# A gated two-layer cross-attention and expert network on one core: an output chain moved forward by two attention steps

## The chip, the cores and the metric

One core of a Trainium2 chip runs the whole program in one launch. The metric is the device time of an execution in microseconds; three runs of the kernel before gave 273.18, 275.67 and 277.38, median 275.67. The core has five engines that work side by side, each through its own instructions in the order in which they are written: TensorE (PE, with its weight loads PEld), VectorE (DVE), ScalarE (ACT), GpSimd (POOL) and SyncE (SP), which only starts DMAs here. They wait for each other through semaphores.

## The reference

The input `x` is 8 batches of 128 rows by 128 numbers; `ctx` has the same shape. Four layers follow each other, each added to `x` with a gate tanh(g): (1) a windowed attention with one head, (2) a feed-forward layer with two routed and one shared expert, (3) a cross-attention, (4) a layer with 16 experts. The change lies in (3) and (4):

```
xn, cn = LN(x), LN(ctx)                     # with scale and bias
q = xn @ Wq ; k, v = split(cn @ Wkv)        # 16 heads of 64
k, v = concat(null_k, k), concat(null_v, v) # one extra key and value for all heads
out = softmax(q*scale @ k.T) @ v @ Wo
x   = x + tanh(g) * (LN(out) * s + b)

xf = LN(x)
p  = softmax(xf @ gate_w.T)                 # 16 experts in 4 groups of 4
keep the 2 groups with the largest sums of their 2 best (p + gate_b)
w  = p of the 2 best experts in the kept groups, else 0
x  = x + tanh(g) * (sum_e w_e*(silu(xf@We1_e+be1)*(xf@We3_e+be3)@We2_e+be2_e) + shared expert)
```

## The kernel before, in words

The 8 batches form two groups of 4; a tile of a group is 128 x 512 numbers (128 x 4 batches x 128), one PSUM bank in fp32. Matrices that have to be exact are products of three matmuls (`product`, L473 to L476), high parts and low parts apart. Nothing plans the work: the order on each engine is that of five hand-written loops, and a step must stand at fitting places in all of them.

**The attention** has `STEPS` = 16 steps: step s is group s // 8 and head pair s % 8. In turn k of the loop (L853 on TensorE, L1104 on ScalarE, L1483 on VectorE, L447 on GpSimd) several steps are in work at once:
- TensorE: `scores(k)` (L677) into two of four banks 0 to 3; `attend(k-3)` (L702), probabilities times values into bank 6; one or two `second_unit`s (L730), the keys `k_n` or values `v_n` that group 1 will need, into bank 5; `turn_probs(k-2, 0)` (L694), a transpose of the first head's probabilities into bank 4; `project(k-4)` (L717), times Wo, added up in bank 7; `query(k+1)` (L671) into bank 5; `turn_probs(k-2, 1)`.
- ScalarE: `probabilities(k-1)` (L1051), an exponent for the null key (`pz`, L1056) and eight for the scores; `attended_out(k-3)` (L1045); `query_out(k+1)` (L1034).
- VectorE: `sums(k-2)` (L1347), the reciprocal sums, which release GpSimd; `shift(k)` (L1334): two reduces for the maxima, their minimum with the null score (`nm`, L1343) and the difference `d0` (L1344) that `pz` is made from; the unit's copy (`second_out`, L1362); the two `probs_copy` (L1356), bank 4 to SBUF, between which TensorE refills the bank.
- GpSimd: `normalise(k-2)` (L417), probabilities times reciprocal sums, 128 x 512 for either head; `null_prob` (L438); in turns 4 to 9 also the low parts of expert weights (`low`, L378).

Bank 5 is shared: every user stands in the list `MISC` (L39 to L49), and TensorE fills it for the next only when the one before has been read (`misc`, L620).

**Group 0's output and gate chain** runs beside group 1's steps. After project 7, `turn_null(0)` (L738, turn 10) and `add_null(0)` (L745, end of turn 11) complete bank 7. VectorE copies it to `z` (`output_copy`, L1374, turn 12), takes its statistics (`output_spread`, end of turn 12; `spread` is L1153), scales it (`output_scaled`, turn 13; `scaled` is L1166). GpSimd makes the reciprocal root (`power`, L352), multiplies by the gain (L423) and adds the residual (L427). Statistics and scaling of the new rows follow in turns 14 and 15, their transpose (`moe_rows`, L754) in turn 15, the gate's logits (`moe_logits`, L761) in 16. The gate itself, some 35 small operations on VectorE (L1405 to L1447), runs in one piece in turn 17, behind the last copies.

**The end.** The loop runs on to turn 19 for the last attend, project and null steps. `moe_weights` (L768) transposes the gate's weights; ScalarE copies them twice and VectorE makes their low part (L1075, L1449). Then follow 18 units m, 9 for each group: `moe_up` (L775) two products, `silu` (L1068), `moe_spread_weights` (L785, "spread": a row's weight of this expert on all partitions), `gated` (L1454: two VectorE operations), `moe_down` (L795). Spread m waits for gated product m-1. Group 1's output chain, in the same steps as group 0's, stands between these units on VectorE.

SyncE's DMAs are all issued early except the three stores at the end (L334), which wait for the final sums.

Of the kernel before, what the change touches and what calls it, by code (L numbers as in the profile page):

```python
# [6 lines left out]
GB = 4  # L7
# [25 lines left out]
AHEAD = 2  # L33
ROWS_1, NULL_1 = 3, 5
UNITS = {**{k: [("k", k)] for k in range(6)}, **{k: [("v", k - 6)] for k in range(6, 13)},
         13: [("k", 6), ("v", 7)], 14: [("k", 7)]}


def misc_order():  # L39
    order = ["q0", "ns_0", "q1", "k_0", "k_1", "q2"]  # L40
    for k in range(AHEAD, STEPS):
        order += [f"{kind}_{n}" for kind, n in UNITS.get(k, [])]
        if k + 1 < STEPS:
            order.append(f"q{k + 1}")
        order += {ROWS_1: ["x2_1"], NULL_1: ["ns_1"], 10: ["p0_0"], 15: ["x3_0"]}.get(k, [])
    return order + ["lg_0", "p0_1", "cT_0", "x3_1", "lg_1", "cT_1"]
# [12 lines left out]
def gated_layers(nc, x, ctx_in, ctxT_in, wredT_in, cols_in, rows_in, w1_in, w2_in, wqT_in, wkT_in,  # L59
# [6 lines left out]
    with ExitStack() as stack:  # L66
# [180 lines left out]
        s_full, d0_ready, exp_done = sem("s_full"), sem("d0_ready"), sem("exp_done")  # L247
        pz_ready, p0n_ready = sem("pz_ready"), sem("p0n_ready")
# [91 lines left out]
        def _(pool):  # L340
# [82 lines left out]
            def output_gain(g):  # L423
                pool.wait_ge(o_norm, g + 1)
                pool.tensor_tensor(z[g], z[g], rep(st[:, :], GB), op=ALU.mult).then_inc(xb_ready, 1)

            def output_add(g):  # L427
                pool.wait_ge(xb_ready, NG + g + 1)
                pool.tensor_tensor(xr[:, GRP[g], :], z[g], xb[g][:, :, :],
                                   op=ALU.add).then_inc(x3_ready, 1)  # L430

# [4 lines left out]
            attention_input(0)  # L436

# [8 lines left out]

            for k in range(AHEAD, STEPS + 2):  # L447
                normalise(k - 2)
                null_prob(k - 2)
# [3 lines left out]
                if k in (12, 14):  # L453
                    power()
                if k == 13:
                    output_gain(0)
                    output_add(0)
# [14 lines left out]
        def _(pe):  # L472
# [244 lines left out]
            def project(s):  # L717
# [6 lines left out]
                for b in range(GB):  # L724
                    batch = slice(b * P, (b + 1) * P)
                    mm = pe.matmul(bank[7][:, batch], oT[s % 2][:, batch], wo[:, hp, :],  # L726
                                   start=(hp == b == 0), stop=False, skip_group_check=True)
# [17 lines left out]
            def add_null(g):  # L745
                pe.wait_ge(misc_read, misc_uses(f"p0_{g}"))
                for b in range(GB):
                    batch = slice(b * P, (b + 1) * P)
                    mm = pe.matmul(bank[7][:, batch], p0T[:, batch], nw[:, :], start=False, stop=True,
                                   skip_group_check=True)  # L750
                mm.then_inc(o_full, 1)
# [55 lines left out]
            def moe_bias(g):  # L807
                for b in range(GB):
# [44 lines left out]
            for k in range(AHEAD, STEPS + 4):  # L853
                if k < STEPS:
                    scores(k)
                if 3 <= k < STEPS + 3:
# [54 lines left out]
        def _(act):  # L911
# [192 lines left out]
            for k in range(AHEAD, STEPS + 4):  # L1104
                if 1 <= k <= STEPS:
                    probabilities(k - 1)
                if 3 <= k < STEPS + 3:
# [514 lines left out]
```

## Time and profile before

| | |
|---|---|
| runs, us | 273.18, 275.67, 277.38 |
| profiled execution, us | 273.95, of which the span of the trace is 272.2 |
| TensorE busy | 235.8 us (87%), weight loads 183.8 |
| VectorE busy | 172.2 us (63%) |
| ScalarE busy | 131.4 us (48%) |
| GpSimd busy | 77.9 us (29%) |
| mean granted clock of TensorE | 0.981 |
| chain that ended last | TensorE 66%, VectorE 19%, ScalarE 6%, GpSimd 4%, issue 3%, DMA 1% |

Busy time is the union of an engine's instructions; the chain is followed back from the last instruction, at each step to what released it. The granted clock is 1 at 2.4 GHz and 0.5 at 1.2 GHz. A releaser in brackets is inferred from semaphores.

### The profile page before, as it was taken

Reading aid. Unit: us, or ns where it says so; the run is one execution under the profiler, and the core shown is the slowest. Engines: PE = TensorE matmul, PEld = TensorE weight load, DVE = VectorE, ACT = ScalarE, POOL = GpSimd, SP = SyncE. Lnnn points to the kernel's source line nnn. Section 1 sums busy time; section 2 is a strip of 40 time slices with the busy share of each in tenths; the row PEclk is TensorE's granted clock in tenths of the full one; section 3 lists DMA queues with packets and bytes.
Section 4 is the critical chain, followed back from the end, with each engine's and each line's share of the span. In section 5 each row is a group of like instructions: output and inputs, shape, how many; then the busy total and the mean of one; then the engine's idle time right before and its main releaser. Section 6 shows DMA issues by size and latency. Waiting matters only on the chain.

```text
span 272.2 us, 4842 instructions
## 1 busy us (share of the span) xinstructions
PE 235.8 (87%) x1694; PEld 183.8 (68%) x1694; DVE 172.2 (63%) x496; ACT 131.4 (48%) x427; POOL 77.9 (29%) x104
## 2 busy tenths in 40 slices
PE   2877999999999977989999898877677589988995
PEld 0554587778988655767777675555566378866884
DVE  2888884234414785657777767498438677696563
ACT  2386854444646465657777555145514212633220
POOL 4224734001300431435555333164430052000000
PEclk9999999999999997999999999799999979999999
DMA  6950002000004000000000000000000000000101
GB/s 244 364 238 0 2 1 89 0 0 2 0 0 165 12 1 4 0 2 0 2 0 4 0 4 0 0 2 0 1 2 1 0 0 2 0 1 2 39 0 41
DMA packets 3084, 8.36 MB, mean 31 GB/s; under 512 B 610, under 2 KB 1012, under 8 KB 3060
## 3 DMA queue, kind: packets, MB, share of 16 engines
q1 hardware_dynamic: 2772, 7.72, 7.7%
q10 hardware_dynamic: 288, 0.33, 0.3%
q8 instruction: 14, 0.23, 0.3%
q14 instruction: 10, 0.08, 0.1%
HBM read 7.52 MB, written 0.52 MB: 30 GB/s over the span
## 4 chain that ended last, share of the span: by engine, by line
PE 66%; DVE 19%; ACT 6%; POOL 4%; issue 3%; DMA 1%; DVEq 0%; ACTq 0%; POOLq 0%
PE bank L645 8%; PE bank L544 6%; PE bank L474 6%; PE bank L476 6%; PE bank L475 5%; PE bank L690 5%; PE bank L699 5%; PE bank L726 4%; PE bank L802 4%; PE bank L713 3%; PE bank L540 3%; DVE xh L1172 2%; DVE stats L1157 2%; ACT ctx L1064 1%; DVE kT L1461 1%
## 5 line engine op out<-in xcount | busy, mean ns | idle before, releaser
L913 ACT ACTIVATE tiles<-bank 128x512 f32<-128x512 f32 x34 | 20.8, 612 | 44.8 <-PE bank L476 37.0
L1360 DVE COPY turned_raw<-bank 128x512 f32<-128x512 f32 x32 | 22.0, 686 | 24.7 <-PE bank L699 24.6
L357 POOL TENSOR_TENSOR rstd<-ve,mhalf 128x4 f32<-128x4 f32 x12 | 12.2, 1019 | 59.3 <-DVE ve L1162 59.2
L474 PE MATMUL bank<-turned,ups 128*128 128x512 f32 x60 | 28.4, 473 | 0.0
L645 PEld LDWEIGHTS bank<-w,tiles 128*128 128x128 f32 x192 | 24.4, 191 | 5.4 <-issue 4.5
L1072 ACT ACTIVATE kT<-bank,cols 128x512 f32<-128x512 f32 x18 | 12.3, 686 | 32.4 <-PE bank L476 32.4
L1019 ACT ACTIVATE tiles<-bank,cols 128x512 f32<-128x512 f32 x24 | 16.5, 687 | 22.9 <-PE bank L476 22.6
L420 POOL TENSOR_TENSOR ctx<-ctx,rr 128x512 f32<-128x512 f32 x16 | 16.3, 1039 | 32.8 <-DVE rr L1354 32.8
L645 PE MATMUL bank<-w,tiles 128*128 128x128 f32 x192 | 25.5, 277 | 0.0
L475 PE MATMUL bank<-turned,ups 128*128 128x512 f32 x60 | 23.7, 396 | 0.0
L476 PE MATMUL bank<-turned,ups 128*128 128x512 f32 x60 | 23.7, 395 | 0.0
L1064 ACT ACTIVATE ctx<-bank,nm 128x128 f32<-128x128 f32 x64 | 22.4, 382 | 1.0 <-PE bank L699 1.0
L1064 ACT ACTIVATE tiles<-bank,nm 128x128 f32<-128x128 f32 x64 | 22.4, 380 | 0.0
L544 PE MATMUL bank<-wvc,cnT 128*128 128x512 f32 x32 | 18.1, 649 | 2.4 <-DVE kT L1365 2.4
L802 PEld LDWEIGHTS bank<-late,kT 128*128 128x128 f32 x144 | 19.4, 199 | 1.1
L713 PE MATMUL bank<-turned_raw,v 128*64 128x128 f32 x256 | 17.8, 282 | 2.4 <-DVE turned_raw L1360 2.4
L420 POOL TENSOR_TENSOR tiles<-tiles,rr 128x512 f32<-128x512 f32 x16 | 16.3, 1038 | 11.6 <-DVE rr L1354 11.6
L1461 DVE SCALAR_TENSOR_TENSOR kT<-bank,cols,kT 128x512 f32<-128x512 f32 x18 | 13.5, 749 | 9.5 <-ACT kT L1072 9.4
L802 PE MATMUL bank<-late,kT 128*128 128x128 f32 x144 | 19.5, 283 | 0.0
L690 PE MATMUL bank<-kT,tiles 64*128 64x128 f32 x256 | 18.8, 289 | 0.4 <-ACT tiles L913 0.4
L690 PEld LDWEIGHTS bank<-kT,tiles 64*128 64x128 f32 x256 | 16.9, 196 | 2.9 <-ACT tiles L913 2.7
L379 POOL TENSOR_TENSOR ups<-ups_raw,ups 128x384 fp32r<-128x384 f32 (+1 forms) x9 | 10.3, 1139 | 28.1 <-ACT ups L913 28.1
(215 smaller groups left out, 513.1 us busy)
## 6 DMA issues: line engine op xcount, KB each, us to landing
ups_raw<-in_we SPq DMA_DIRECT2D x2, 576.0 KB, 4.6
ups_raw<-in_w SPq DMA_DIRECT2D x1, 768.0 KB, 9.4
w<-in_w SPq DMA_DIRECT2D x1, 768.0 KB, 11.7
late<-in_we SPq DMA_DIRECT2D x1, 576.0 KB, 3.7
xr<-in_x SPq DMA_DIRECT2D x2, 256.0 KB, 3.5
ctx<-in_ctx SPq DMA_DIRECT2D x1, 512.0 KB, 5.9
late<-in_wkT SPq DMA_DIRECT2D x1, 512.0 KB, 6.7
ups_raw<-in_wvT SPq DMA_DIRECT2D x1, 512.0 KB, 10.1
```

Of the source, the lines that this page charges most:

```text
L420: pool.tensor_tensor(pr[s % 2][r], pr[s % 2][r], bc(rr[:, s % 2, 4 * r:4 * r + 4], P), op=ALU.mult).then_inc(pn_ready, 1)
L474: pe.matmul(dst, a[0], b[0], start=start, stop=False, skip_group_check=True)
L475: pe.matmul(dst, a[0], b[1], start=False, stop=False, skip_group_check=True)
L476: return pe.matmul(dst, a[1], b[0], start=False, stop=stop, skip_group_check=True)
L544: return pe.matmul(bank[k][:, :], cnT[:, (g * GB + b) * P:(g * GB + b + 1) * P], wvc[:, 4 * half:4 * half + 4, :], start=True, stop=True)
L645: mm = pe.matmul(bank[6 + g][:, b * P:(b + 1) * P], hraw[u % 4][:, b * P:(b + 1) * P], w2[:, (j + 8) % 12, :], start=(j == b == 0), stop=( ...
L690: mm = pe.matmul(bank[2 * (s % 2) + r][:, batch], qT[s % 2][half, batch], kT[half, hp, batch], start=False, stop=True, skip_group_check=True)
L713: mm = pe.matmul(bank[6][half, batch], v[:, b, hp, half], pT[s % 2][r][:, batch], start=True, stop=True)
L802: mm = pe.matmul(bank[6 + g][:, b * P:(b + 1) * P], graw[m % 3][:, b * P:(b + 1) * P], we2[:, (n + 8) % 9, :], start=(n == b == 0), stop=( ...
L913: return act.activation(dst, src, ACT.Copy, **kw)
L1064: act.activation(pr[s % 2][r][:, b, :], b4(2 * (s % 2) + r)[:, b, :], ACT.Exp, bias=nm[:, s % 2, i:i + 1], accum_out=rs[:, s % 2, i:i + 1] ...
L1360: dve.tensor_copy(pT[s % 2][r], bank[4][:, :]).then_inc(pT_sb, 1)
```

## The change

Group 0's output chain moves ahead by one to two turns and the logits with it: `add_null(0)` stands before query 12 in turn 11, output copy and statistics at the end of turn 11, scaling in 12, statistics and scaling of the new rows in 13, transpose in 14, logits in 15. The gate's parts stand in turns 15 to 17 between the copies of the probabilities, its last part behind the loop. In the output's scaling VectorE takes over the gain and the addition from GpSimd. The difference `d0` moves from VectorE to GpSimd, behind `normalise`. The copies of the units of turns 2, 3 and 11 to 14 move from VectorE to ScalarE. The loop ends two turns earlier; the last steps are written out in a new order, and group 1's chain starts one unit later on VectorE. In the gate's weights ScalarE makes the high part straight from the bank, VectorE the low part too, and a plain copy for the bias matmul follows behind.

```diff
+UNITS_ACT = (2, 3, 11, 12, 13, 14)
...
-        order += {ROWS_1: ["x2_1"], NULL_1: ["ns_1"], 10: ["p0_0"], 15: ["x3_0"]}.get(k, [])
-    return order + ["lg_0", "p0_1", "cT_0", "x3_1", "lg_1", "cT_1"]
+        order += {ROWS_1: ["x2_1"], NULL_1: ["ns_1"], 10: ["p0_0"], 14: ["x3_0"], 15: ["lg_0"]}.get(k, [])
+    return order + ["p0_1", "cT_0", "x3_1", "lg_1", "cT_1"]
# GpSimd
-            def output_gain(g):
-                pool.wait_ge(o_norm, g + 1)
-                pool.tensor_tensor(z[g], z[g], rep(st[:, :], GB), op=ALU.mult).then_inc(xb_ready, 1)
-
-            def output_add(g):
-                pool.wait_ge(xb_ready, NG + g + 1)
-                pool.tensor_tensor(xr[:, GRP[g], :], z[g], xb[g][:, :, :],
-                                   op=ALU.add).then_inc(x3_ready, 1)
...
+            def null_difference(s):
+                pool.wait_ge(nm_ready, s + 1)
+                if s >= 2:
+                    pool.wait_ge(pz_ready, s - 1)
+                pool.tensor_tensor(two(d0[:, s % 2, :]), two(nm[:, s % 2, :]), by_head(ns0, s),
+                                   op=ALU.subtract).then_inc(d0_ready, 1)
+            for s in range(AHEAD):
+                null_difference(s)
             for k in range(AHEAD, STEPS + 2):
                 normalise(k - 2)
+                if k < STEPS:
+                    null_difference(k)
                 null_prob(k - 2)
...
-                if k in (12, 14):
+                if k in (11, 13):
                     power()
-                if k == 13:
-                    output_gain(0)
-                    output_add(0)
...
-                if k == 16:
-                    moe_bias_rows(0)
+            moe_bias_rows(0)
             power()
-            output_gain(1)
-            output_add(1)
             power()
             moe_bias_rows(1)
 # TensorE
             def moe_bias(g):
+                pe.wait_ge(misc_read, misc_uses(f"cT_{g}"))
...
                 if k >= 4:
                     project(k - 4)
+                if k == PAIRS + 3:
+                    add_null(0)
                 if k + 1 < STEPS:
                     query(k + 1)
...
+                if k == 10:
+                    turn_null(0)
+                if k == 14:
+                    moe_rows(0)
                 if k == 15:
-                    moe_rows(0)
+                    moe_logits(0)
+                if k >= 2:
+                    turn_probs(k - 2, 1)
                 if k == 16:
-                    moe_logits(0)
-                if k in (10, 18):
-                    turn_null(k // 18)
-                if k == 17:
                     pe.wait_ge(we_lo, 6)
                     pe.wait_ge(exp_done, 8 * (STEPS - 1))
                     moe_up(0)
-                if k == 18:
+                if k == 17:
                     pe.wait_ge(exp_done, 8 * STEPS)
                     moe_up(1)
-                if 2 <= k < STEPS + 2:
-                    turn_probs(k - 2, 1)
-                if k in (11, 19):
-                    add_null(k // 19)
+            project(STEPS - 2)
+            turn_null(1)
+            attend(STEPS - 1)
+            add_null(1)
             moe_weights(0)
+            project(STEPS - 1)
 # ScalarE
             def high_part(g):
                 act.wait_ge(misc_full, misc_uses(f"cT_{g}"))
+                copy(cTs[g][0:EXPERTS, :], bank[5][0:EXPERTS, :]).then_inc(chi_ready, 1)
+            def combine_copy(g):
+                act.wait_ge(c_ready, g + 1)
                 copy(cTf[g][:, :], bank[5][0:EXPERTS, :]).then_inc(misc_read, 1)
-                act.wait_ge(misc_read, misc_uses(f"cT_{g}"))
-                copy(cTs[g][0:EXPERTS, :], cTf[g][:, :]).then_inc(chi_ready, 1)
+            def second_out(kind, n):
+                act.wait_ge(misc_full, misc_uses(f"{kind}_{n}"))
+                if kind == "k":
+                    copy(kT[:, n, :], bank[5][:, :]).then_inc(misc_read, 1)
+                else:
+                    half, b = divmod(n, GB)
+                    copy(v[:, b, 4 * half:4 * half + 4, :], b4(5)).then_inc(misc_read, 1)
...
                     attended_out(k - 3)
+                if k in UNITS_ACT:
+                    for kind, n in UNITS[k]:
+                        second_out(kind, n)
                 if k + 1 < STEPS:
                     query_out(k + 1)
...
-                if k == 18:
-                    silu(0)
+                if k >= 16:
+                    silu(k - 16)
...
-            silu(1)
+            attended_out(STEPS - 1)
             high_part(0)
+            combine_copy(0)
 # VectorE
                 if s >= 2:
                     dve.wait_ge(exp_done, 8 * (s - 1))
+                    dve.wait_ge(d0_ready, s - 1)
...
-                link(dve.tensor_tensor(two(nm[:, s % 2, :]), two(nmx[:, s % 2, :]), by_head(ns0, s), op=ALU.min))
-                dve.tensor_tensor(two(d0[:, s % 2, :]), two(nm[:, s % 2, :]), by_head(ns0, s),
-                                  op=ALU.subtract).then_inc(d0_ready, 1)
+                dve.tensor_tensor(two(nm[:, s % 2, :]), two(nmx[:, s % 2, :]), by_head(ns0, s),
+                                  op=ALU.min).then_inc(nm_ready, 1)
...
             def output_spread(g):
-                dve.wait_ge(*((o_full, 2) if g else (o_read, 1)))
+                dve.wait_ge(*((out_done, STEPS) if g else (o_read, 1)))
...
             def output_scaled(g):
-                scaled(output_of(g), lambda b: z[g][:, b, :], (o_norm, 1))
+                src, k = output_of(g), norms[1] % 2
+                norms[1] += 1
+                for b in range(GB):
+                    last = dve.scalar_tensor_tensor(z[g][:, b, :], src(b), mv[:, k, b, 0:1], st[:, :],
+                                                    op0=ALU.subtract, op1=ALU.mult)
+                last.then_inc(o_norm, 1)
+                dve.wait_ge(o_norm, g + 1)
+                dve.wait_ge(rstd_ready, norms[1])
+                dve.wait_ge(xb_ready, g + 1)
+                for b in range(GB):
+                    last = dve.scalar_tensor_tensor(xr[:, g * GB + b, :], z[g][:, b, :], rstd[:, k, b:b + 1],
+                                                    xb[g][:, b, :], op0=ALU.mult, op1=ALU.add)
+                last.then_inc(x3_ready, 1)
...
-                dve.tensor_tensor(cTs[g][32:32 + EXPERTS, :], cTf[g][:, :],
+                dve.tensor_tensor(cTs[g][32:32 + EXPERTS, :], bank[5][0:EXPERTS, :],
 
...
-            for k in range(AHEAD, STEPS + 3):
-                if k < STEPS + 2:
+            for k in range(AHEAD, STEPS + 2):
+                if 2 <= k < STEPS + 1:
                     sums(k - 2)
                 if k == 2:
                     mlp_output(1)
                 if k < STEPS:
                     shift(k)
-                if k == 12:
-                    output_copy()
-                for kind, n in UNITS.get(k, []):
-                    second_out(kind, n)
+                if k == 13:
+                    moe_spread(0)
+                if k not in UNITS_ACT:
+                    for kind, n in UNITS.get(k, []):
+                        second_out(kind, n)
+                if k == 16:
+                    gate_probs(0)
+                if k >= 2:
+                    probs_copy(k - 2, 0)
+                if k == 10:
+                    null_probs(0)
                 if k == 15:
-                    moe_scaled(0)
-                if 2 <= k < STEPS + 2:
-                    probs_copy(k - 2, 0)
-                if k in (10, 18):
-                    null_probs(k // 18)
-                if 2 <= k < STEPS + 2:
+                    gate_start(0)
+                if k == 16:
+                    gate_pairs(0)
+                if k == 17:
+                    gate_lower(0)
+                if k >= 2:
                     probs_copy(k - 2, 1)
+                if k == 14:
+                    moe_rows(0)
                 if k == 2:
                     attention_norm(1)
                 if k == ROWS_1:
                     attention_rows(1)
+                if k == 11:
+                    output_copy()
+                    output_spread(0)
                 if k == 12:
-                    output_spread(0)
+                    output_scaled(0)
                 if k == 13:
-                    output_scaled(0)
-                if k == 14:
-                    moe_spread(0)
-                if k == 15:
-                    moe_rows(0)
+                    moe_scaled(0)
                 if k == 16:
-                    gate_start(0)
-                if k == 17:
-                    gate_probs(0)
-                    gate_pairs(0)
+                    sums(STEPS - 1)
                     gate_groups(0)
-                    gate_lower(0)
-                    gate_experts(0)
+            null_probs(1)
+            gate_experts(0)
             gated(0)
             low_part(0)
-            output_spread(1)
             for m in range(1, 18):
                 gated(m)
                 if m == 1:
+                    output_spread(1)
+                if m == 2:
                     output_scaled(1)
-                if m == 2:
                     moe_spread(1)
                 if m == 3:
                     moe_scaled(1)
```

## Rows read from the trace of the kernel before

**Rows 1.** Stretches: length; busy PE, PEld, DVE, ACT, POOL; granted clock; DMA

```profile
139.40:145.40 6.00, 6.00 (x58) 4.61 (x57) 4.55 (x9) 4.41 (x21) 3.16 (x4) 1.00 0.00 0
92.40:109.80 17.40, 13.71 (x113) 9.73 (x114) 12.84 (x35) 11.73 (x54) 6.48 (x9) 0.90 0.01 2
159.50:225.80 66.30, 50.10 (x396) 38.91 (x395) 44.59 (x149) 25.69 (x100) 23.54 (x27) 0.95 0.00 1
```

**Rows 2.** Timeline of TensorE, step 10: start us, us, line, operation, [idle before <-releaser]

```profile
145.36 0.39 PE L683 MATMUL bank<-maskb,first 64*128 64x512 bf16 x2
...
146.77 1.09 PE L713 MATMUL bank<-turned_raw,v 128*64 128x128 f32 x16
147.79 1.13 PE L544 MATMUL bank<-wvc,cnT 128*128 128x512 f32 x2
148.76 0.60 PE L699 MATMUL bank<-ident,ctx 128*128 128x128 f32 x4
```

**Rows 3.** Timeline of TensorE, later waits

```profile
171.43 2.07 PE L544 MATMUL bank<-wvc,cnT 128*128 128x512 f32 x2 [2.43 <-DVE kT L1365]
...
181.96 0.66 PE L699 MATMUL bank<-ident,ctx 128*128 128x128 f32 x4 [2.02 <-POOL ctx L420]
...
215.69 0.50 PE L792 MATMUL bank<-cTs,selr 128*128 128x512 f32 x1 [0.66 <-DVE cTs L1451]
218.78 0.77 PE L792 MATMUL bank<-cTs,selr 128*128 128x512 f32 x1 [2.58 <-DVE kT L1467]
...
225.79 0.47 PE L792 MATMUL bank<-cTs,selr 128*128 128x512 f32 x1 [0.18 <-DVE kT L1467]
```

**Rows 4.** Timeline of TensorE, queries 3 and 4

```profile
97.28 0.50 PE L474 MATMUL bank<-turned,wqc 128*128 128x512 f32 x1 [1.50 <-DVE kT L1365]
...
103.75 0.50 PE L474 MATMUL bank<-turned,wqc 128*128 128x512 f32 x1 [1.14 <-DVE kT L1365]
```

**Rows 5.** Timeline of ScalarE, steps 2 and 3

```profile
92.97 0.20 ACT L1056 ACTIVATE pz<-d 128x8 f32<-128x8 f32 x1
...
98.77 0.20 ACT L1056 ACTIVATE pz<-d 128x8 f32<-128x8 f32 x1
...
101.61 0.64 ACT L913 ACTIVATE tiles<-bank 128x512 f32<-128x512 f32 x1
```

**Rows 6.** Timeline of VectorE, end of step 12 and step 13

```profile
166.16 0.86 DVE L1157 BATCH_NORM_STATS2 stats<-cn 128x6 f32<-128x128 f32 x4
...
169.25 0.53 DVE L1343 TENSOR_TENSOR nm<-nmx,ns 128x8 f32<-128x8 f32 x1
169.81 0.96 DVE L1344 TENSOR_TENSOR d<-nm,ns 128x8 f32<-128x8 f32 x1
```

**Rows 7.** Timeline of GpSimd, step 13

```profile
167.72 1.02 POOL L357 TENSOR_TENSOR rstd<-ve,mhalf 128x4 f32<-128x4 f32 x1 [5.95 <-DVE ve L1162]
168.71 2.04 POOL L420 TENSOR_TENSOR tiles<-tiles,rr 128x512 f32<-128x512 f32 x2
170.70 0.21 POOL L439 TENSOR_TENSOR p0n<-pz,rr 128x8 f32<-128x8 f32 x1
```

**Rows 8.** Timeline of VectorE, four products, and four scalings out of PSUM

```profile
22.36 1.13 DVE L1219 SCALAR_TENSOR_TENSOR xr<-bank,rr,xr 128x128 f32<-128x128 f32 x4 [0.74 <-PE bank L508]
...
218.55 1.36 DVE L1172 TENSOR_SCALAR cn<-bank,mv,rstd 128x128 f32<-128x128 f32 x4
```

**Rows 9.** Timeline of VectorE, gate of group 0 and gated product 3

```profile
209.66 0.44 DVE L1398 MAX8 top<-msp 128x8 f32<-128x24 f32 x4
...
211.22 0.67 DVE L1372 COPY ctxT<-bank 16x512 f32<-16x512 f32 x1
...
224.10 0.75 DVE L1461 SCALAR_TENSOR_TENSOR kT<-bank,cols,kT 128x512 f32<-128x512 f32 x1
```

**Rows 10.** Timeline of TensorE, two spreads one unit apart

```profile
251.93 0.39 PE L792 MATMUL bank<-cTs,selr 128*128 128x512 f32 x1
...
254.45 0.40 PE L792 MATMUL bank<-cTs,selr 128*128 128x512 f32 x1
```

More of the change, by code:

```diff
@@ L247, in gated_layers @@
         s_full, d0_ready, exp_done = sem("s_full"), sem("d0_ready"), sem("exp_done")
+        nm_ready = sem("nm_ready")
         pz_ready, p0n_ready = sem("pz_ready"), sem("p0n_ready")
@@ L726, in project @@
                     mm = pe.matmul(bank[7][:, batch], oT[s % 2][:, batch], wo[:, hp, :],
-                                   start=(hp == b == 0), stop=False, skip_group_check=True)
+                                   start=(hp == b == 0), stop=(s == STEPS - 1), skip_group_check=True)
                 mm.then_inc(out_done, 1)
@@ L748, in add_null @@
                     batch = slice(b * P, (b + 1) * P)
-                    mm = pe.matmul(bank[7][:, batch], p0T[:, batch], nw[:, :], start=False, stop=True,
+                    mm = pe.matmul(bank[7][:, batch], p0T[:, batch], nw[:, :], start=False, stop=(g == 0),
                                    skip_group_check=True)
-                mm.then_inc(o_full, 1)
+                if g == 0:
+                    mm.then_inc(o_full, 1)
             def moe_rows(g):
@@ L852, in _ @@
             query(2)
-            for k in range(AHEAD, STEPS + 4):
+            for k in range(AHEAD, STEPS + 2):
                 if k < STEPS:
                     scores(k)
-                if 3 <= k < STEPS + 3:
+                if k >= 3:
                     attend(k - 3)
@@ L1103, in _ @@
             query_out(2)
-            for k in range(AHEAD, STEPS + 4):
+            for k in range(AHEAD, STEPS + 2):
                 if 1 <= k <= STEPS:
                     probabilities(k - 1)
-                if 3 <= k < STEPS + 3:
+                if k >= 3:
                     attended_out(k - 3)
+                if k in UNITS_ACT:
+                    for kind, n in UNITS[k]:
+                        second_out(kind, n)
                 if k + 1 < STEPS:
@@ L1114, in _ @@
                     null_score_copy(1)
-                if k == 15:
+                if k == 14:
                     act.wait_ge(misc_full, misc_uses("x3_0"))
                     copy(x3T[0][0], bank[5][:, :]).then_inc(x3_hi, 1)
-                if k == 16:
+                if k == 15:
                     act.wait_ge(misc_read, misc_uses("lg_0"))
                     act.activation(ex[:, :, :], sh[:, :, :], ACT.Exp).then_inc(ex_ready, 1)
-                if k == 18:
-                    silu(0)
+                if k >= 16:
+                    silu(k - 16)
                 if 4 <= k < 10:
@@ L1139, in _ @@
                     high_part(1)
+                    combine_copy(1)
         @block.vector
@@ L1482, in _ @@
                 second_out("k", s)
-            for k in range(AHEAD, STEPS + 3):
-                if k < STEPS + 2:
+            for k in range(AHEAD, STEPS + 2):
+                if 2 <= k < STEPS + 1:
                     sums(k - 2)
@@ L1489, in _ @@
                     shift(k)
-                if k == 12:
-                    output_copy()
-                for kind, n in UNITS.get(k, []):
-                    second_out(kind, n)
-                if k == 15:
-                    moe_scaled(0)
-                if 2 <= k < STEPS + 2:
-                    probs_copy(k - 2, 0)
-                if k in (10, 18):
-                    null_probs(k // 18)
-                if 2 <= k < STEPS + 2:
+                if k == 13:
[9 more added lines that the diff above has]
+                    null_probs(0)
+                if k == 15:
+                    gate_start(0)
[3 more added lines that the diff above has]
+                    gate_lower(0)
+                if k >= 2:
                     probs_copy(k - 2, 1)
+                if k == 14:
+                    moe_rows(0)
                 if k == 2:
```

1 line of the change is left out of this document (removed).

## The prediction

> **What bounds the kernel now.** I read the stretches first. In a plain attention step TensorE is busy for all 6.00 us of 6.00, at full clock [rows 1]; in such steps (6 to 9) nothing that frees another engine can help. From the start of step 12 to the fourth spread of the expert stage it is busy 50.1 of 66.3 us at a mean granted clock of 0.95 [rows 1]: 16.2 us idle, and 0.05 x 66.3 = 3.3 us lost to the lower clock. Nearly 20 us lie in that stretch. The early stretch around steps 2 and 3 has 3.7 us idle, and a clock of 0.90 over 17.4 us, 1.7 us more [rows 1].
>
> Then one step on TensorE, by the starts of its pieces [rows 2]: scores 1.41 us, attend 1.02, unit 0.97, and 2.6 for first turn, project, query and second turn (about 0.5, 0.8, 0.8, 0.5). Last the long waits [rows 3]: at 171.43, 2.43 us for VectorE's copy of unit k_6; at 181.96, 2.02 us for GpSimd's normalise; at 218.78, 2.58 us for a gated product on VectorE. Behind the first and third the matmuls run slow (the pair at 171.43 takes 2.07 us; the unit of a plain step is through in 0.97): two falls to half clock, 1.7 us each of the 3.3. Behind the 2.02 us no fall shows.
>
> **Part one, steps 2 and 3.** Before, queries 3 and 4 wait 1.50 and 1.14 us for k copies behind the shift on VectorE [rows 4]. These copies go to ScalarE, which needs 101.61 - 98.77 = 2.84 us from a null exponent to the next copy [rows 5]. In step 2 its exponents begin at 92.97 [rows 5], so the copy (0.6) runs 95.8 to 96.4, and query 3 starts 0.8 us sooner. In step 3 the copy stands behind exponents and attended copy, and ends 3.9 us after the exponents' start, near 101.9; query 4 starts at 102.0 instead of 103.75: 1.75 sooner in all. With some 1.8 us idle in place of 3.7 I let the clock hold: its 1.7 us come back, less 0.5 because step 4 still waits for its own copy on VectorE. **Gain 2.9 us**; bounds 1.2 (the fall stays) and 3.5. Behind the new waits on ScalarE stand only the query's copy and the next exponents, which can't start before anyway.
>
> **Part two, the null difference.** VectorE loses a 128x8 subtraction a step, as long as 0.96 us when GpSimd is busy beside it [rows 6]. GpSimd gains one like its null product, 0.21 us [rows 7]. It waits there for the minimum, behind a normalise of 2.04 us; the null product, the power and the low parts are queued behind it. A held minimum ends with GpSimd's running instruction (169.78; the first half of the normalise begun at 168.71 is then done) [rows 6, 7], so the difference follows at once. ScalarE wants it in the next step; after scores (1.4) and some 2.3 us of shift, 2.3 us of slack are left. Cost and gain zero in steps 4 to 10: TensorE bounds them. The shift's new wait, on the difference two steps back, is long met.
>
> **Part three, steps 11 to 15**, on the old clock (part one shifts all of it).
> - Step 11 only changes its order; step 12 starts at 159.5 as before.
> - Step 12: before it lets the normalise go, VectorE now makes the output copy and the output's statistics. From such statistics to the normalise, with GpSimd's power between, are 168.71 - 166.16 = 2.55 us [rows 6, 7]. With two copies (0.68 each [rows 9]) and half a normalise (1.02), the first turn comes 4.9 us into the step. TensorE is there after 1.41 + 1.02 + 0.97 = 3.4: **a new wait of 1.6**. Step 13 begins at 167.2.
> - Step 13: two sets of four products replace scale, gain and add: 2 x 1.13 us by the nearest row, the same operation with one input in PSUM [rows 8]. The two units hide them. The k_6 copy on ScalarE comes 2.84 + 0.6 + 0.6 = 4.1 us into the step, so v_7 waits 0.8 instead of 2.43. The next statistics (1.5) hold one probability copy back: 0.5. No fall of the clock. Step 14 begins at 175.6.
> - Step 14: no 2.02 wait, but the rows' turn comes straight behind query 15 and waits for that query's copy, 0.8 (0.64 [rows 5], and the query's last columns). Step 15 begins at 182.9.
> - Step 15 takes the logits (1.3 us of TensorE, from step 16), and waits 0.4 for a normalise and 0.9 at its end, because a probability copy stands behind the gate's start. Attend 13 begins at 189.8.
>
> **Part four, steps 16, 17 and the end.** One loop turn goes. A unit's up part is 1.4 us (a whole unit 2.52 [rows 10], less spread and down, 1.1). Either step is attend, turn, project, turn, up: 4.2. Then project, null turn, attend, null product, gate turn, project, up: 6.0. Waits: 0.9 and 0.4 for normalise and copies, 0.4 before the gate's turn, since the expert half of the gate (211.22 - 209.66 = 1.6 us [rows 9]) follows the null copy. The first spread starts at 189.8 + 14.4 + 1.7 = 206.0, before at 215.69 [rows 3]: **9.7 us sooner**. Of two ScalarE copies in the gate's chain one goes; for group 0 that is in this figure, for group 1 it is 0.6 more. The copy for the bias now waits for VectorE's low part, and behind it a silu that has time.
>
> **Part five, what the last steps' new order costs.** Group 1's statistics now stand behind gated product 1: the second spread waits 1.1 instead of 2.58. But scale (1.36 + 1.13 [rows 8]) and the next statistics (1.5) now lie together between gated 2 and 3: 4.0 us of VectorE in one piece. TensorE has little over 2 us to do until then, and a gated product takes 1.7 from its start to the spread's [rows 3, 9]. **A new wait of 3.0**; the fourth spread starts at 215.7, before at 225.79 [rows 3]: 10.1 sooner. That wait is longer than either that lowered the clock: 1.7 us more. From there TensorE bounds as before. No DMA is moved.
>
> **The sum.** -2.9 - 10.1 + 1.7 - 0.6 = -11.9 us. The profiled execution took 273.95 us (its span 272.2 and 1.75 around it), which gives 262.1. The median shown, 275.67, is 1.7 above that execution; on its scale 263.8. I say **264.0**. Two terms are badly known: the gate pieces beside GpSimd, between no hold (-0.5) and both normalises in full (+4); and the clock, between no fall in the last part (-1.7) and two more (+3.4).
>
> **A rule against it.** The gate used to run while GpSimd was idle; now its pieces lie between copies while normalise runs. Rows show what that does to a small operation with two tensors in SBUF: 0.96 us, until GpSimd's instruction ends [rows 6]. I count two such holds in step 16, half a microsecond on TensorE.
> The Trainium skill (GPSIMD Engine Reference, Key points) has GpSimd share its SBUF interfaces with VectorE, and names as contending not only operations with two SBUF inputs but also those in a two-port mode. For the first kind [rows 6] agree; by the second the gate's small copies and compares in steps 16 and 17 would be held too, which is rival (a).
>
> **The rivals.** (a) *Most gate pieces are held.* They lie beside two normalises of 2.04 us; a hold there delays a probability copy and so a turn. Some 3 of these 4 us reach TensorE: 267. For it, the 0.96; against it, much of the gate has one input. Chance 0.22. (b) *The clock stays up at the fourth spread*: 262. The falls at 2.43 and 2.58 speak against it, the fuller steps ahead of it for it. Chance 0.16. (c) *The waits come back where the old ones were*, within 2%: the holds of (a), the early fall stays (1.7), one more fall in steps 12 to 17 (1.7), the wait of step 12 doubled (1.6): 264 + 8 = 272. Chance 0.14. (d) *Slower: the difference comes too late from GpSimd.* Behind normalise and low parts it would hold the exponents and stretch every step. It decides from 2.3 us behind the minimum; 1.3 us beyond that in 14 steps is 18 us, and 282. Against it, GpSimd is busy 3.2 of 6.0 us in a plain step [rows 1], and the low parts are queued behind the difference. Chance 0.03. The forecast has 0.42; 0.03 is left for what I don't see.
>
> **Range and chances.** Forecast, (a) and (b) hold 0.80. With the bounds above, and two microseconds of difference between runs, they reach from 259.5 to 270. Two per cent, 5.5 us, is about what a measurement of this kernel can tell from no change. Faster by more: 0.42 + 0.22 + 0.16, and part of the unseen: 0.82. Same, mostly (c): 0.15. Slower: 0.03.
>
> **What would show it.** Queries 3 and 4 0.8 and 1.75 us sooner, and full clock at 106 us. One wait of 1.6 us before step 12's first turn, ended by GpSimd. Unit v_7 waiting 0.8 for ScalarE. The first spread near 10 us sooner, counted from step 12. The fourth spread waiting 3 us for a gated product, at half clock behind it. I am wrong if plain steps are longer than 6.0 us, if several gate pieces are near 1 us, or if the first spread comes less than 6 us sooner.

## The result, and the profile after

The changed kernel takes 261.62 us (four runs, 261.38 to 261.75), the kernel before beside it 274.44 (273.18 to 277.38): a ratio of 0.955, 95% interval 0.952 to 0.958. The forecast was 264.0 in a range of 259.5 to 270. The profiled execution took 261.65 us, its span 259.9, so 12.3 us went (forecast 11.9).

Executions of one kernel differ in how often TensorE's clock falls, and their mean granted clock tells it: before ran at 0.956 to 0.994, the changed kernel each time at 0.993. Where less than 2 us matter, runs of equal mean clock are compared below. That is a rough measure: it doesn't say where a fall lay, and seven runs of the kernel before at 0.980 and 0.981, beside experiment 3, took 273.95 to 274.98.

The page's first part, busy time by engine, of the changed kernel:

```profile
PE 233.1 (90%) x1694; PEld 181.6 (70%) x1694; DVE 167.8 (65%) x481; ACT 135.1 (52%) x434; POOL 76.1 (29%) x116
```

Stretches of the changed kernel (columns as in [rows 1]): a plain step, the early stretch, from step 12 to the fourth spread, the piece behind that spread, and from it to the end.

```profile
137.00:142.97 5.97, 5.97 (x59) 4.57 (x57) 4.38 (x9) 4.38 (x22) 3.36 (x5) 1.00 0.00 0
92.40:109.80 17.40, 15.30 (x131) 10.55 (x130) 12.92 (x34) 13.83 (x60) 8.00 (x13) 1.00 0.01 2
156.64:212.57 55.93, 46.96 (x395) 36.27 (x395) 45.01 (x152) 29.07 (x110) 19.25 (x27) 1.00 0.00 1
212.57:216.50 3.93, 3.92 (x18) 3.50 (x19) 2.24 (x6) 0.56 (x1) 1.28 (x1) 0.57 0.02 4
212.57:259.90 47.33, 42.67 (x255) 36.77 (x255) 28.95 (x83) 13.54 (x19) 1.28 (x1) 0.96 0.04 12
```

Beside [rows 1] the long stretch went from 66.3 to 55.9 us, its idle time from 16.2 to 9.0, and its clock is full. The one fall that is left stands behind the fourth spread, at 0.57: from there to the fifth spread it takes 5.89 us (to 218.46), before 4.31. Group 1's first spread waits 0.50 us (at 235.38) instead of 1.16 (at 247.68). So the last row is 0.9 us longer than the 46.41 that the same work took before. A plain step is as long as it was.

TensorE's waits in the changed kernel, in the form of [rows 3, 4]:

```profile
96.38 0.50 PE L472 MATMUL bank<-turned,wqc 128*128 128x512 f32 x1 [0.72 <-ACT kT L918]
...
101.96 0.50 PE L472 MATMUL bank<-turned,wqc 128*128 128x512 f32 x1 [0.25 <-ACT kT L918]
...
156.64 0.39 PE L681 MATMUL bank<-maskb,first 64*128 64x512 bf16 x2
...
161.73 0.66 PE L697 MATMUL bank<-ident,ctx 128*128 128x128 f32 x4 [1.52 <-POOL ctx L422]
...
168.60 1.12 PE L542 MATMUL bank<-wvc,cnT 128*128 128x512 f32 x2 [0.69 <-ACT kT L918]
...
171.97 0.63 PE L697 MATMUL bank<-ident,tiles 128*128 128x128 f32 x4 [0.22 <-DVE turned_raw L1380]
...
178.79 0.66 PE L757 MATMUL bank<-ident,xh 128*128 128x128 f32 x4 [0.69 <-ACT tiles L918]
...
182.69 0.66 PE L697 MATMUL bank<-ident,tiles 128*128 128x128 f32 x4 [0.57 <-POOL tiles L422]
...
186.78 1.09 PE L711 MATMUL bank<-turned_raw,v 128*64 128x128 f32 x16 [0.78 <-DVE turned_raw L1380]
188.21 0.65 PE L697 MATMUL bank<-ident,ctx 128*128 128x128 f32 x4 [0.34 <-POOL ctx L422]
...
190.10 0.63 PE L697 MATMUL bank<-ident,ctx 128*128 128x128 f32 x4 [0.35 <-DVE turned_raw L1380]
...
200.51 0.60 PE L771 MATMUL bank<-ident,comb 128*16 128x128 f32 x4 [0.31 <-DVE comb L1478]
...
203.21 0.40 PE L791 MATMUL bank<-cTs,selr 128*128 128x512 f32 x1
204.48 0.47 PE L791 MATMUL bank<-cTs,selr 128*128 128x512 f32 x1 [0.87 <-DVE kT L1499]
...
212.57 0.76 PE L791 MATMUL bank<-cTs,selr 128*128 128x512 f32 x1 [2.46 <-DVE kT L1499]
```

Four differences add up to the 12.3 us. Step 12 starts 2.8 us sooner (before at 159.47). From there to the first spread it is 46.57 instead of 56.22 us, 9.65 less. From the first spread to the fourth it is 9.36 instead of 10.10, 0.74 less. From the fourth to the end it is 0.92 more.

The second of these is the largest. Its stretch, first before, then after:

```profile
159.47:215.69 56.22, 42.78 (x364) 32.96 (x363) 36.26 (x122) 24.35 (x98) 18.93 (x23) 0.97 0.00 1
156.64:203.21 46.57, 41.04 (x364) 31.97 (x364) 36.49 (x120) 27.27 (x108) 17.23 (x25) 1.00 0.01 2
```

TensorE's idle time went from 13.4 to 5.5 us; the other 1.7 us are busy time, the same instructions at full clock.

### The profile page after: what moved, and what is told of

Read it like the earlier page. It is cut to its first block, busy times and chain, and to the rows that moved or that the text cites. A ratio compares the mean times of both kernels' runs of the same rounds, so it can differ in the third digit from the quotient of the medians.

```text
span 259.9 us, 4863 instructions
## 1 busy us (share of the span) xinstructions
PE 233.1 (90%) x1694; PEld 181.6 (70%) x1694; DVE 167.8 (65%) x481; ACT 135.1 (52%) x434; POOL 76.1 (29%) x116
## 4 chain that ended last, share of the span: by engine, by line
PE 65%; DVE 18%; ACT 7%; issue 5%; POOL 2%; DMA 1%; DVEq 0%; POOLq 0%; ACTq 0%
PE bank L643 8%; PE bank L472 6%; PE bank L474 6%; PE bank L473 6%; PE bank L542 5%; PE bank L697 4%; PE bank L724 4%; PE bank L801 4%; PE bank L688 3%; PE bank L538 3%; PE bank L711 3%; DVE stats L1177 2%; ACT ctx L1069 2%; DVE xh L1192 2%; DVE kT L1499 1%
## 5 line engine op out<-in xcount | busy, mean ns | idle before, releaser
L688 PE MATMUL bank<-kT,tiles 64*128 64x128 f32 x256 | 17.8, 279 | 0.4 <-ACT tiles L918 0.4
L688 PEld LDWEIGHTS bank<-kT,tiles 64*128 64x128 f32 x256 | 16.1, 188 | 2.6 <-ACT tiles L918 2.5
L542 PE MATMUL bank<-wvc,cnT 128*128 128x512 f32 x32 | 17.2, 618 | 0.7 <-ACT kT L918 0.7
```

The lines of the kernel that those rows point to most:

```text
L542: return pe.matmul(bank[k][:, :], cnT[:, (g * GB + b) * P:(g * GB + b + 1) * P], wvc[:, 4 * half:4 * half + 4, :], start=True, stop=True)
L688: mm = pe.matmul(bank[2 * (s % 2) + r][:, batch], qT[s % 2][half, batch], kT[half, hp, batch], start=False, stop=True, skip_group_check=True)
```

## The experiments

**1. The copies of steps 2 and 3 alone undone.**

```diff
-UNITS_ACT = (2, 3, 11, 12, 13, 14)
+UNITS_ACT = (11, 12, 13, 14)
```

> The changed kernel with the copies of the units of steps 2 and 3 back on VectorE. My theory (the waits there and the fall of the clock behind them go together, 2.9 us): 264.5 us, queries 3 and 4 wait near 1.5 and 1.1 us, and the clock is at half from about 106 us for some 3 us. Rival 1 (the clock falls for another reason and stayed up through something else in the change): 263.0, the waits return and the clock does not fall. Rival 2 (the early waits are absorbed later): within 0.5 us of 261.6.

Measured: 262.24 us (262.13 to 262.59), all at clock 0.993, 0.6 more than the change. Queries 3 and 4 waited only 0.70 and 0.94 us for VectorE, with no half clock behind them; query 4 starts 0.57 us later than in the change. The old waits did not come back: my reason for part one fell.

**2. The null difference alone back on VectorE.** In `shift`:

```diff
-  dve.tensor_tensor(nm ...).then_inc(nm_ready, 1)
+  link(dve.tensor_tensor(nm ...))
+  dve.tensor_tensor(d0 ..., op=ALU.subtract).then_inc(d0_ready, 1)
```

> The changed kernel with the null difference back on VectorE. My theory (cost and gain zero where TensorE bounds the step; a held instruction more per step in steps 12 to 15): plain steps stay at 5.97 us; the time is 261.6 to 262.4. Rival (the difference on GpSimd is a main part of the gain because it frees VectorE from a hold of 0.96 us in each step of the forward chain): 263.5 to 265, with longer waits before the second turns of steps 13 to 15.

Measured: 263.87 us (262.14 to 264.51). The six runs lie by their clock: 262.14 and 262.28 at 0.993, 263.8 to 263.9 at 0.986 and 0.987, 264.4 and 264.5 at 0.981. At 0.993 that is 0.6 more than the change. In its trace query 4 starts as early as in the change (101.98), but query 5 waits 0.28 us for the copy of k_4, and step 15 starts 0.66 later (180.47 against 179.81), at full clock up to there. The median lies in the rival's range, but of the longer waits that the rival names only the one of step 13 shows (0.41 for 0.22). Four of the six runs had a lower mean clock than any of the change's; why, no run here shows.

**3. Both undone, and each put alone into the kernel before.** These three settle what experiments 1 and 2 left. The first makes both edits above in the changed kernel.

> The changed kernel with both early parts undone: unit copies of steps 2 and 3 and the null difference back on VectorE. Theory (each of the two parts alone takes out the early loss): queries 3 and 4 wait about 1.5 and 1.1 us for VectorE again, half clock behind them at 103 to 107, time 264.3 to 265.5 and above either single undoing at an equal number of other clock falls. Rival (the parts are worth only the 0.6 us that each showed alone): waits stay below 1 us, no half clock there, at most 263.0.

In the kernel before, the copies alone:

```diff
 # ScalarE, behind attended_out
+if k in (2, 3):
+    for kind, n in UNITS[k]: second_out(kind, n)
 # VectorE
-for kind, n in UNITS.get(k, []): second_out(kind, n)
+if k not in (2, 3):
+    for kind, n in UNITS.get(k, []): second_out(kind, n)
```

> The kernel before with the unit copies of steps 2 and 3 on ScalarE and nothing else. Theory: queries 3 and 4 wait about 0.7 and 0.2 us, no half clock behind them, 2.3 to 3 us faster than before (271.4 to 272.1 beside 274.4). Rival (the early gain needs the difference too): under 1 us.

And the difference alone: `null_difference` in GpSimd's loop behind `normalise(k - 2)`, and in `shift`

```diff
-  link(dve.tensor_tensor(nm ...))
-  dve.tensor_tensor(d0 ..., op=ALU.subtract).then_inc(d0_ready, 1)
+  dve.tensor_tensor(nm ...).then_inc(nm_ready, 1)
```

> The kernel before with the null difference on GpSimd and nothing else. Theory: query 3 waits 0.7 and query 4 0.9 us, no half clock behind them, 2 to 3 us faster than before; the waits of steps 12 to 17 change by less than 0.6 us each. My prediction's part two (no gain from the difference): within 0.5 us of before.

Measured: both undone, 264.29 us (263.05 to 266.29); at clock 0.993 it is 263.05 and 263.06, 1.4 more than the change. TensorE of that kernel, queries 3 and 4 and the fourth spread:

```profile
97.19 0.50 PE L468 MATMUL bank<-turned,wqc 128*128 128x512 f32 x1 [1.49 <-DVE kT L1381]
...
103.66 0.50 PE L468 MATMUL bank<-turned,wqc 128*128 128x512 f32 x1 [1.14 <-DVE kT L1381]
...
214.90 0.47 PE L787 MATMUL bank<-cTs,selr 128*128 128x512 f32 x1 [2.46 <-DVE kT L1495]
```

The waits of [rows 4] are back, to 0.01 us. The half clock behind them is not: from 92 us to the fourth spread this execution ran at 1.00, as the change did. The fourth spread starts 2.33 us later than in the change, so by the traces the two parts are worth 2.3 us together. The 1.4 compares whole runs, whose falls may lie at other places.

The copies alone, in the kernel before: 273.13 beside 274.77, a ratio of 0.995 (0.992 to 0.999). At equal clocks it is 269.92 beside 271.56 (both 0.994) and 271.4 to 271.6 beside 273.18 (both 0.987): 1.6 to 1.7 us. Queries 3 and 4 waited 0.73 and 0.20 as expected, but the clocks of its ten runs (0.950 to 0.994) spread like those of before. I had expected 2.3 to 3.

The difference alone, in the kernel before: 269.69 (268.89 to 272.69), a ratio of 0.983 (0.975 to 0.991). At equal clocks it is 268.9 and 269.1 beside 271.56 (0.994), and 270.26 beside 273.18 (0.987): 2.4 to 2.9 us; the rest of the 5.1 between the medians is how often the clock fell. TensorE of this kernel:

```profile
96.28 0.50 PE L486 MATMUL bank<-turned,wqc 128*128 128x512 f32 x1 [0.70 <-DVE kT L1377]
...
102.56 0.50 PE L486 MATMUL bank<-turned,wqc 128*128 128x512 f32 x1 [0.94 <-DVE kT L1377]
...
167.78 1.12 PE L556 MATMUL bank<-wvc,cnT 128*128 128x512 f32 x2 [1.43 <-DVE kT L1377]
```

Both early waits are shorter, and the one of 2.43 us before v_7 [rows 3] has lost 1.0. For the early waits, VectorE and GpSimd show why around step 2, first before:

```profile
95.12 1.27 POOL L414 TENSOR_TENSOR xma<-xr,bt 128x512 f32<-128x512 f32 x1
...
95.65 0.76 DVE L1343 TENSOR_TENSOR nm<-nmx,ns 128x8 f32<-128x8 f32 x1
96.45 0.17 DVE L1344 TENSOR_TENSOR d<-nm,ns 128x8 f32<-128x8 f32 x1
96.54 0.68 DVE L1365 COPY kT<-bank 128x512 f32<-128x512 f32 x1
```

then with the difference on GpSimd:

```profile
95.45 0.17 DVE L1356 TENSOR_TENSOR nm<-nmx,ns 128x8 f32<-128x8 f32 x1
95.54 0.68 DVE L1377 COPY kT<-bank 128x512 f32<-128x512 f32 x1
```

and GpSimd of the same kernel:

```profile
95.70 0.21 POOL L443 TENSOR_TENSOR d<-nm,ns 128x8 f32<-128x8 f32 x1 [2.80 <-DVE nm L1356]
...
97.02 1.27 POOL L415 TENSOR_TENSOR xma<-xr,bt 128x512 f32<-128x512 f32 x1
```

Before, the layer norm's addition of 1.27 us ran on GpSimd from 95.12 to 96.39, and VectorE's minimum ended with it. Now the difference stands ahead of that work in GpSimd's order, and GpSimd waits for the minimum with empty hands. The minimum takes 0.17, and the key copy starts 1.0 us sooner: 0.6 is the shorter minimum, 0.2 the subtraction behind it, and 0.2 the two subtractions of steps 0 and 1, by which the minimum starts sooner.

The 1.0 us before v_7 have another reason. VectorE of the same kernel in step 13:

```profile
166.63 0.50 DVE L1356 TENSOR_TENSOR nm<-nmx,ns 128x8 f32<-128x8 f32 x1
167.05 0.68 DVE L1377 COPY kT<-bank 128x512 f32<-128x512 f32 x1
```

Here the normalise holds the minimum as before (0.50, before 0.53 [rows 6]). But the subtraction that stood behind it and was held for 0.96 us [rows 6] is gone: from the minimum's start to the copy of k_6 it is 0.42 us, before 1.45 (169.25 to 170.70).

The copies on ScalarE take the same key copies out of VectorE's way; so at query 4 the parts stand in for each other: it starts 1.75 us sooner by the copies alone, 1.19 by the difference alone, and 1.79 in the change. What the difference gains alone before v_7 is no gain in the change, where that copy is on ScalarE.

**4. The copies of steps 11 to 14 undone.**

```diff
-UNITS_ACT = (2, 3, 11, 12, 13, 14)
+UNITS_ACT = (2, 3)
```

> The changed kernel with the unit copies of steps 11 to 14 back on VectorE, behind the shift and, in step 13, behind the statistics of the new rows. My theory (VectorE's place in the queue was the price of the old copies): unit v_7 waits about 4 us for k_6's copy instead of 0.69, with a fall of the clock behind it: 261.6 + 3.4 + 1.7 = 266.7, at least 265. Rival (the copies only fill VectorE's idle time; other waits shrink by as much): 262 to 263.

Measured: 266.09 us (265.45 to 267.62), 4.5 more than the change. Its TensorE:

```profile
172.04 1.32 PE L542 MATMUL bank<-wvc,cnT 128*128 128x512 f32 x2 [3.96 <-DVE kT L1385]
...
174.01 1.91 PE L724 MATMUL bank<-wo,tiles 128*128 128x128 f32 x8
```

One wait of 3.96 us before v_7 in place of 0.69, and the projection behind it takes 1.91 instead of 1.06. The output's scaling may stand ahead on VectorE only because ScalarE makes the copy.

**5. The gate in one piece,** behind the last sums, as it was.

```diff
-  if k == 16: gate_probs(0)
-  if k == 16: gate_pairs(0)
-  if k == 17: gate_lower(0)
+  gate_probs(0); gate_pairs(0); gate_groups(0); gate_lower(0)   # after the loop
   null_probs(1)
```

> The changed kernel with the gate of group 0 in one piece behind the last copy of the probabilities; only its start stays in step 15. My theory (the pieces between copies pay because the gate is then done when the last project is, although four of them are held by GpSimd): the waits of steps 16 and 17 get 0.75 us shorter, the gate's turn comes some 1.6 us later: 263.2, between 262.7 and 264. Rival (the holds eat the gain of cutting the gate): 261.0 to 261.9.

Measured: 266.87 us (265.19 to 270.86), 265.64 without the slowest run, where I had expected 263.2. TensorE of this kernel:

```profile
200.86 1.15 PE L747 MATMUL bank<-nw,ctxT 16*128 16x128 f32 x8 [2.18 <-DVE ctxT L1392]
...
206.84 0.40 PE L791 MATMUL bank<-cTs,selr 128*128 128x512 f32 x1
```

The null product waits 2.18 us behind the gate, the gate's turn comes 2.0 later (at 202.50), and from there to the first spread it takes 4.34 us at a clock of 0.61 instead of 2.70. So the first spread comes 3.6 later, and 1.6 of that is a fall, which I had not priced; the four runs had clocks of 0.960 to 0.987. But beside no normalise the pieces are short; VectorE of this kernel:

```profile
196.03 0.22 DVE L1447 TENSOR_TENSOR pb<-ex,g4r 128x64 f32<-128x64 f32 x1
...
198.09 0.17 DVE L1432 COPY want<-top 128x8 f32<-128x8 f32 x1
...
198.99 0.17 DVE L1465 TENSOR_SCALAR keep<-gsr 128x16 f32<-128x16 f32 x1
```

The same three in the change:

```profile
187.36 0.87 DVE L1447 TENSOR_TENSOR pb<-ex,g4r 128x64 f32<-128x64 f32 x1
...
192.28 0.86 DVE L1432 COPY want<-top 128x8 f32<-128x8 f32 x1
...
194.53 1.01 DVE L1465 TENSOR_SCALAR keep<-gsr 128x16 f32<-128x16 f32 x1
```

and GpSimd of the change beside them:

```profile
187.11 2.04 POOL L422 TENSOR_TENSOR ctx<-ctx,rr 128x512 f32<-128x512 f32 x2 [3.00 <-DVE rr L1374]
...
192.07 2.04 POOL L422 TENSOR_TENSOR tiles<-tiles,rr 128x512 f32<-128x512 f32 x2 [2.75 <-DVE rr L1374]
...
194.23 1.27 POOL L444 TENSOR_TENSOR xr<-xr,bs2row 128x512 f32<-128x512 f32 x1
```

Each long piece ends with a half of a normalise or with the bias rows (`keep` at 195.54, the rows at 195.50). With a fourth, the sum `sc` behind `pb` (0.96 in the change, 0.23 here), they lose 0.65 + 0.73 + 0.69 + 0.84 = 2.9 us of VectorE. TensorE pays at most 0.35 of it, before the second turn of step 16, where this kernel has no wait; the 0.34 before the first turn stands in this kernel too (at 188.26). In step 17 it pays nothing.

**6. GpSimd's bias rows one power later,** as a test of that reading.

```diff
-  moe_bias_rows(0); power(); power()
+  power(); moe_bias_rows(0); power()
```

> The changed kernel with GpSimd's addition of the bias rows of group 0 behind the next power, so that it no longer runs beside the lower half of the gate in step 17. My theory (a small VectorE operation from SBUF to SBUF waits until GpSimd's running instruction ends): the compare of that half takes 0.17 us instead of 1.01; the time stays at 261.6 within 0.3, because the last attend does not wait for it. Rival (the long compare has another reason, its first use of a tile say): it stays near 1.0.

VectorE of this kernel:

```profile
194.72 0.16 DVE L1465 TENSOR_SCALAR keep<-gsr 128x16 f32<-128x16 f32 x1
```

1.01 became 0.16: the hold is GpSimd's. The one run took 261.9 us, within 0.3 of the change, so there is no sign that the hold lay on the path.

**7. The old order of the last steps.**

```diff
   low_part(0)
+  output_spread(1)
   for m in range(1, 18):
       gated(m)
-      if m == 1: output_spread(1)
-      if m == 2: output_scaled(1); moe_spread(1)
+      if m == 1: output_scaled(1)
+      if m == 2: moe_spread(1)
```

> The changed kernel with group 1's output statistics in front of gated product 1 again, its scaling behind gated 1 and the next statistics behind gated 2, as in the kernel before. My theory (the new order puts 3.8 us of VectorE between gated 2 and 3, and the wait of 2.46 us at the fourth spread lowers the clock): spread 2 waits 2.0 instead of 0.87, spread 3 about 1.2, spread 4 under 0.6; the fourth spread comes 0.5 us sooner and the clock stays up: 259.4, between 258.9 and 260.2. Rival 1 (the longer wait at spread 2 lowers the clock as before): 260.9 to 261.5. Rival 2 (the new order is a part of the gain): 262.5 or more.

Measured: 259.62 us (259.56 to 260.21), 2.0 less than the change. Its TensorE:

```profile
205.57 0.47 PE L791 MATMUL bank<-cTs,selr 128*128 128x512 f32 x1 [1.97 <-DVE kT L1499]
...
209.23 0.47 PE L791 MATMUL bank<-cTs,selr 128*128 128x512 f32 x1 [0.91 <-DVE kT L1499]
...
212.12 0.47 PE L791 MATMUL bank<-cTs,selr 128*128 128x512 f32 x1
...
216.44 0.40 PE L791 MATMUL bank<-cTs,selr 128*128 128x512 f32 x1
```

Waits of 1.97 and 0.91 stand where 0.87 and 2.46 were. The fourth spread is 0.45 sooner, and from it to the fifth it takes 4.3 us instead of the 5.9 (212.57 to 218.46) at half clock. This part of the change costs 2.0 us, 0.45 by its waits and the rest by the fall behind the long one.

**8. The output's statistics behind the shift of step 12** instead of at the end of step 11 (with GpSimd's power one turn later, to match).

```diff
   if k == 11: output_copy()
-              output_spread(0)
+  if k == 12: output_spread(0)        # behind shift(12)
```

> The changed kernel with the output's statistics of group 0 behind the shift of step 12 and in front of its first probability copy, GpSimd's power behind that step's normalise; before they stood at the end of step 11 and held the normalise back. My theory (the wait of 1.52 us in step 12 is the price of the place, not of the work): that wait goes, 0.1 to 0.4 us appear before the second turn: 260.4, between 260.1 and 260.8. Rival (VectorE is the bound from step 11 on, so the wait moves on to step 13): 261.3 to 261.8.

Measured: 260.47 us (259.06 to 262.58). Its TensorE:

```profile
162.74 0.63 PE L697 MATMUL bank<-ident,ctx 128*128 128x128 f32 x4 [0.40 <-DVE turned_raw L1380]
...
211.51 0.47 PE L791 MATMUL bank<-cTs,selr 128*128 128x512 f32 x1 [2.46 <-DVE kT L1499]
...
215.81 0.40 PE L791 MATMUL bank<-cTs,selr 128*128 128x512 f32 x1
```

The 1.52 us before step 12's first turn are gone for 0.40 at its second. By clock the runs took 259.06 (1.0), 260.45 and 260.49 (0.993) and 262.58 (0.980); at 0.993 it is 1.1 less than the change. This execution kept full clock behind the same 2.46 us at the fourth spread.

**9. Experiments 7 and 8 together,** both diffs in one kernel.

> Both edits together: the statistics of step 12 behind the shift, and the last steps' order of the kernel before. My theory (they mend two waits that have nothing to do with each other): the gains add, 258.3, between 257.6 and 259.2. Rival (the second stretch takes back what the first gives): 259.4 or more.

Measured: 258.65 us (258.50 to 259.19), a ratio of 0.942 (0.939 to 0.945) to before, and 3.0 less than the change: faster than both kernels.

## Why the prediction was right, and where not

**The middle, parts three and four: right, with some luck in the sum.** 9.65 us from step 12 to the first spread, forecast 9.7. The new waits came where they were named: step 12 1.52 (1.6), v_7 0.69 (0.8), step 13 0.22 (0.5), step 14 0.69 (0.8), step 15 0.57 and 0.78 (0.4 and 0.9), steps 16 and 17 0.69 (1.3), gate turn 0.31 (0.4). Experiments 4 and 5 show two conditions on which it rests: the copies of steps 11 to 14 on ScalarE, and the gate cut up. The sum comes out so close because two errors cancel: the waits are 5.5 us together where 6.7 were forecast, and TensorE's work is 1.2 more than counted, 1.0 of it from attend 13 to the first spread (15.4 us busy, counted 14.4).

No run undoes the move of the chain itself, or gives gain and addition back to GpSimd. That one of these took out the wait of 2.02 us for a normalise [rows 3] follows only from what did not: the wait stands at 2.01 in both kernels of experiment 3 that alter the kernel before, and it doesn't return in experiments 2, 4 and 5. Which of the two did it is open.

**The last steps, part five: right in place and sign.** The second spread waits 0.87 (1.1), the fourth 2.46 (3.0), and the clock fell behind it. The fall was priced at 1.7; the fourth to the fifth spread takes 5.89 us with it and 4.30 without (experiment 8), so 1.6. The 0.6 for group 1 came as 0.66. Rival (b) did not happen in the change's runs, all at 0.993.

**Early, parts one and two: right in sum, wrong in cause.** Query 4 comes 1.79 us sooner (1.75), and step 12 2.8 (2.9). But "cost and gain zero" for the difference fails: it is worth 2.4 to 2.9 us alone before and 0.6 here. I had looked at its length and at steps 4 to 10. In step 2 GpSimd now waits, and the addition that had held VectorE's minimum stands behind the difference; in step 13 a held subtraction is gone (1.0 us before v_7, alone); and even in step 4, where TensorE was to be the bound, the key copy comes sooner (0.28 in experiment 2).

The clock's term was too large. I had given 1.7 us to the fall, less 0.5 for a wait in step 4, which did not come. With the same two waits back (experiment 3) the traced execution had no fall there, and from query 4 to step 12 it took 55.10 us; before took 55.72, so its fall cost 0.6. With the waits shortened in the kernel before, the clocks spread as before. The waits alone don't settle the fall. Both parts together are worth 2.1 us at step 12 (158.76 against 156.64), at full clock in either trace. That the early sum came out at 2.8 is luck in part.

**From the sum to the median: wrong.** I added the 1.7 us by which the median shown stood above the profiled execution; the median of the later four stood 0.5 above. The offset is before's scatter by falls, and the change removed most of that. Without it the forecast would have been 262.1, measured 261.6.

**The rivals.** (a) came in part: of some 35 gate pieces four ran near 1 us, forecast two, which is the sign that I had named for being wrong. It was wrong in price, at most 0.35 us of TensorE instead of 3: step 17 had slack for its two.
The Trainium skill (GPSIMD Engine Reference, Key points) has VectorE operations in a two-port mode contend with GpSimd, too. The one-input `want` and `keep` agree with it (0.86 and 1.01 for 0.17); in which mode they ran, no run here shows.
(c) did not come: no wait of the old size in steps 12 to 17. (d) did not: a plain step takes 5.97 us.

## What to carry to other kernels

When a small operation moves to another engine, ask what that engine would have done while it now waits: in step 2 a waiting GpSimd was worth 0.6 us to VectorE, the instruction itself 0.2, and in step 13 the instruction itself 1.0, because it was held. Two parts of a change that free the same copy are not to be added; undo each alone and both together. Give group work to the last steps in the pieces that the slack of TensorE can hide: four microseconds of VectorE in one block cost 2.0 us more than the same work spread over two gated products, most of it by a fall of the clock.

## What the hardware showed unexpectedly

- Two small VectorE operations with one input in SBUF were held by GpSimd like those with two: a 128x8 copy took 0.86 us for 0.17, a 128x16 compare 1.01 for 0.16, until GpSimd's running instruction ended. For the compare experiment 6 shows it, for the copy only the ends that fall together. Not every kind was: MATCH_REPLACE8 behind that copy, beside the second half of the same normalise, took 0.15 (193.25), as with GpSimd idle in experiment 5.
- The same wait of 2.46 us was followed by half clock (0.57 from 212.57 to 216.50) in one kernel and by full clock in another; so were waits of 1.50 and 1.14 (0.90 from 92.4 to 109.8 [rows 1], 1.00 in experiment 3). The wait alone doesn't settle whether the clock falls.
- The same step of the mean clock, from 1.0 to 0.993, cost 1.4 us a run in experiment 8 (259.06 against 260.45 and 260.49), and 0.6 or less in experiment 7 (259.58 and 259.66 at 1.0, 259.56 and 260.21 at 0.993). Where the falls of the untraced runs lay is not known.
